# Two transformer layers on eight cores: rope tables by halves of the tokens, x's halves on two queues, and a new order of work

## The chip, the cores and the metric

One Trainium2 chip (trn2), 8 NeuronCores. All eight run the same program, each on its own sequence of 512 tokens; there is no communication. The metric is the device time of the slowest core in microseconds; lower is better.

## What is computed

Two pre-norm layers on x of shape (8, 512, 128), one sequence for each core, float32, 16 heads of 8:

```python
x = x + L0_attn(layernorm(x))   # inside: h = y + attention(ln(y)); h + silu(ln(h)@w1)*(ln(h)@w3)@w2
x = x + L0_moe(layernorm(x))    # 8 experts, top 2 by softmax of y@router: silu(y@w1[e])@w2[e], weighted
x = x + L1_attn(layernorm(x))   # local window attention plus attention to every 128th key
x = x + L1_moe(layernorm(x))    # 8 experts, top 2: y@We[e] + be[e], weighted
# attention of layer 0: q = rope(y@wq), k = rope(y@wk), causal window of 128
#   rope: o_r = x_r*cos - x_i*sin ; o_i = x_r*sin + x_i*cos, cos and sin by token and pair of dimensions
```

## The kernel before, in words

A core holds its 512 tokens as four tiles of 128 (J or j = 0..3) and two halves of 256 (H = 0, 1). The work is cut into named steps, such as `features(L,H)` (layer, half), `max(L,J,f)` or `hidden_low(H,e)` (half, expert). Each engine (PE, ScalarE, VectorE, POOL) has a function for each step that it takes part in. One long string, `ORDER`, names all 651 steps once (lines 84 to 163). Each engine runs through it and executes the steps that it knows, in that order, so an engine that waits in one step holds up all of its later steps. Semaphores carry the dependences between engines; `done(step)` is the count that a step's semaphore has reached by the order.

**Loads.** SP issues in order (lines 409 to 419): x's first and second half (128 KB each, in rows of 512 bytes), `front` (322 KB: wq, wq with swapped columns, wk, the same swapped, wv and the norms' scales of layer 0), `small`, `masks`, `indicator`, `dense`, `m1`, `m2`, `second`, `we`, `be`. ScalarE issues `ident` (64 KB), `rope` (512 KB: cos and signed sin, each 512 tokens wide) and `identh` (32 KB) (lines 743, 744).

**Start.** `half_stats` and `half_aggr` (VectorE, lines 890 to 906) make the moments of a half of x, `rstd` (POOL, line 1194) the reciprocal deviation, `norm` (VectorE, 912) the normed x, `turn_half` (PE, 428) its transposes, `features` (ScalarE, 754) the scaled features, which needs `front`. `project` (PE, 443) multiplies by wk, swapped wk, wq, swapped wq into two banks. `rope_k` and `rope_q` (VectorE, 917, 923) multiply a bank by cos and sin in one instruction, `rope(H,w)` adds the two products, `high_k`, `high_q` (ScalarE) and `low_k`, `low_q` (VectorE) split the sums into float16 pairs, and `spread` (PE, 458) lays them out by heads. `warm(n)` (PE, 727) does 10, 2, 12 and 2 matmuls on zeros (`WARM`, line 283), with which nothing is computed; the zeros are VectorE's `begin`. ScalarE's `begin` is a dummy exponential. `clear_v` (POOL) clears v and needs `small`; `base` (POOL) makes the residual's base.

**Attention.** For a tile, six `max` fills of scores give the row maxima (PE, then a reduction on VectorE), `max_high`, `max_split`, `max_rows` put them into the key rows, `exp` computes scores again and the exponential, `pv` the product with v, `recip` and `divide` (VectorE) the quotient, `out` and `residual` the output. `blocks_act`, `blocks_dve`, `blocks_pool` build the block-diagonal keys of a group of heads on three engines; `blocks_pool(L,H,3)` (line 1210) is needed by the fifth fill. Then `tile_stats`, `tile_aggr`, `rstd_tile`, `norm_tile`, `turn_tile`, `features_tile`.

**Feed-forward and experts of layer 0.** `ffn_up`, `ffn_tanh`, `ffn_silu`, `ffn_gate`, `ffn_down`, `x1`. For each half and expert e: `moe_up` (PE, 648; for half 0 and even e it waits for `split_m1(e/2)`), `moe_tanh` (ScalarE), `moe_gate` (VectorE), `hidden_high` (ScalarE), `hidden_low` (POOL, 1234), `moe_down` (PE, 666), `moe_scale` (VectorE). Weights are split into float16 pairs by POOL: `split_m1(c)` and `split_m2(c)` for two experts each, `split_we(c)` for the last stage, `bias_pair` (line 1244, needs `be`). Each split is three instructions (lines 1220 to 1222).

**The end.** `expert(j,half)` (PE), `weighed`, `joined` and `gated(j,e)` sum the experts of the last stage; SP stores tile j in the order j = 0..3, tile 3 after `gated(3,8)`, the others after `gated(j,3)` (lines 420 to 424).

Lines of the trace: L413 is the loads of x, L411 the other loads of SP, L744 ScalarE's; L898/L899 half_stats, L884 the zeros, L910 every norm, L440 turn_half, L760 features, L450 to L453 project, L733 warm, L921 and L925 the rope products, L930 their sums, L471 spread, L1220 to L1222 a split, L1237 hidden_low, L662 moe_up, L678 moe_down, L625 ffn_down, L1213 blocks_pool, L1249 to L1251 bias_pair, L1157 gated.

Of the kernel before, what the change touches and what calls it, by code (L numbers as in the profile page):

```python
# [48 lines left out]
def exp_fills(J):  # L49
# [42 lines left out]
    low_k(1) high_q(1) exp(0,0,1) max(0,1,1) exp(0,0,2) low_q(1) max(0,1,2) pv(0,0,0) spread(0,1,0) spread(0,1,1)
    spread(0,1,2) rows_act(0,1,0) rows_dve(0,1,1) max(0,1,3) rows_act(0,1,2) spread(0,1,3) max(0,1,4) split_we(0)
    blocks_act(0,1,1) pv(0,0,1) v(0,1) blocks_dve(0,1,0) max(0,1,5) rows_act(0,1,3) pv(0,0,2) blocks_act(0,1,2)
    max_high(0,1) max(0,2,0) blocks_pool(0,1,3) max_split(0,1) max(0,2,1) max_rows(0,1) recip(0,0) max(0,2,2)
    v_place(0,1) bias_pair divide(0,0) max(0,2,3) exp(0,1,0) exp(0,1,1) residual(0,0) max(0,2,4) out(0,0) max(0,2,5)
    exp(0,1,2) pv(0,1,0) tile_stats(1,0) max_high(0,2) tile_aggr(1,0) max(0,3,0) pv(0,1,1) rstd_tile(1,0)
    max_split(0,2) max(0,3,1) exp(0,1,3) exp(0,1,4) max_rows(0,2) pv(0,1,2) norm_tile(1,0) pv(0,1,3) split_m2(3)
    pv(0,1,4) recip(0,1) features_tile(0,0) divide(0,1) max(0,3,2) turn_tile(1,0) exp(0,2,0) split_m2(0)
    residual(0,1) max(0,3,3) exp(0,2,1) out(0,1) exp(0,2,2) pv(0,2,0) tile_stats(1,1) tile_aggr(1,1) max(0,3,4)  # L100
    exp(0,2,3) exp(0,2,4) max(0,3,5) rstd_tile(1,1) pv(0,2,1) max_high(0,3) pv(0,2,2) max_split(0,3) pv(0,2,3)
    norm_tile(1,1) split_m2(1) features_tile(0,1) max_rows(0,3) turn_tile(1,1) pv(0,2,4) ffn_up(0,0) recip(0,2)
    ffn_up(0,1) split_m2(2) ffn_tanh(0,0) divide(0,2) ffn_silu(0,0) ffn_up(0,2) ffn_tanh(0,1) ffn_gate(0,0)
    ffn_silu(0,1) ffn_tanh(0,2) exp(0,3,0) exp(0,3,1) ffn_gate(0,1) out(0,2) ffn_silu(0,2) split_m1(0) exp(0,3,2)
    ffn_gate(0,2) residual(0,2) ffn_down(0) tile_stats(1,2) tile_aggr(1,2) exp(0,3,3) x1(0) rstd_tile(1,2)
    exp(0,3,4) half_stats(2,0) pv(0,3,0) pv(0,3,1) half_aggr(2,0) norm_tile(1,2) pv(0,3,2) rstd(2,0) pv(0,3,3)
    pv(0,3,4) norm(2,0) turn_tile(1,2) recip(0,3) turn_half(2,0) features_tile(0,2) moe_features(0) divide(0,3)
    out(0,3) moe_low(0) route_logits(0) residual(0,3) moe_up(0,0) tile_stats(1,3) tile_aggr(1,3) moe_up(0,1)
    best(0,0) moe_tanh(0,0) rstd_tile(1,3) best(0,1) below(0,0) which(0,0) gate_exp(0,0) moe_gate(0,0) moe_tanh(0,1)
    chosen(0,0) moe_up(0,2) hidden_high(0,0) norm_tile(1,3) gate_mix(0,0) below(0,1) turn_tile(1,3) hidden_low(0,0)  # L110
    which(0,1) gate_exp(0,1) moe_gate(0,1) features_tile(0,3) moe_tanh(0,2) ffn_up(1,0) chosen(0,1) gate_sum(0,0)
    split_we(1) hidden_high(0,1) gate_recip(0,0) gate_sum(0,1) moe_down(0,0) moe_gate(0,2) ffn_tanh(1,0) ffn_up(1,1)
    gate_mix(0,1) hidden_high(0,2) gate_recip(0,1) gates(0,0) ffn_silu(1,0) ffn_up(1,2) ffn_tanh(1,1) gates(0,1)
    ffn_gate(1,0) hidden_low(0,1) moe_up(0,3) ffn_silu(1,1) ffn_tanh(1,2) moe_scale(0,0) moe_up(0,4) moe_tanh(0,3)
    hidden_low(0,2) ffn_silu(1,2) moe_down(0,1) ffn_gate(1,1) moe_tanh(0,4) ffn_gate(1,2) split_m1(2) moe_down(0,2)
    moe_gate(0,3) ffn_down(1) moe_gate(0,4) hidden_high(0,3) moe_scale(0,1) hidden_high(0,4) moe_up(0,5) x1(1)
# [1237 lines left out]
```

## Time and profile before

| | us |
|---|---|
| median of 3 runs (165.68 to 168.59) | 165.71 |
| the profiled execution, its own time | 165.43 |
| its span, from the first to the last instruction of the slowest core | 163.3 |
| spans of the eight cores | 156.3 to 163.3 |

Busy in the span of the slowest core (core 4): PE 133.9 us, VectorE 116.3, ScalarE 85.5, POOL 83.1. The profile covers one execution; its times are microseconds from the span's start. PEclk, or granted clock, is the share of full speed that TensorE was granted: 1.00 is 2.4 GHz, 0.50 is 1.2 GHz.

### The profile page before, as it was taken

The numbers are of one execution on the slowest core, as the hardware profiler recorded it, in microseconds if no ns is written. First come the engines' busy times: TensorE is split into PE (matmuls) and PEld (weight loads), VectorE is DVE, ScalarE is ACT, GpSimd is POOL, SyncE is SP. The second block draws the span as 40 slices with busy tenths as digits, with TensorE's granted clock in tenths as the row PEclk, the third lists the DMA queues.
The fourth block names the chain that finished last, engine by engine and source line by source line (L and its number), as shares of the span: only waits on it lengthen the run. The fifth ranks groups of instructions, "written<-read, shape, count | busy, mean of one in ns | idle before, by whom it ended". The sixth has DMA issues, their size and how long they took to land.

```text
span 163.3 us, 5590 instructions; the slowest of 8 cores (156.3 to 163.3 us)
## 1 busy us (share of the span) xinstructions
PE 133.9 (82%) x2300; PEld 91.8 (56%) x2300; DVE 116.3 (71%) x352; ACT 85.5 (52%) x195; POOL 83.1 (51%) x132
## 2 busy tenths in 40 slices
PE   0944999698999997683998857978999999999950
PEld 0314545355687786462987746654476578595310
DVE  3210878999868776892379988989889756487584
ACT  0004283578574544760446755994899455562420
POOL 1742049958998961696436592771013011361640
PEclk9996899999999999997599999999999999999996
DMA  6899910000000000000000000000000000000001
GB/s 120 233 157 412 345 40 0 0 4 8 6 4 4 0 4 4 0 0 0 0 4 2 0 0 4 0 4 0 4 4 4 4 4 4 0 4 20 0 16 32
DMA packets 2748, 5.93 MB, mean 36 GB/s; under 512 B 410, under 2 KB 1690, under 8 KB 2460
## 3 DMA queue, kind: packets, MB, share of 16 engines
q1 hardware_dynamic: 2292, 4.96, 10.1%
q10 hardware_dynamic: 432, 0.62, 1.9%
q8 instruction: 18, 0.29, 0.8%
q14 instruction: 6, 0.05, 0.1%
HBM read 5.32 MB, written 0.26 MB: 34 GB/s over the span
## 4 chain that ended last, share of the span: by engine, by line
PE 60%; DVE 11%; POOL 9%; DMA 6%; issue 6%; ACT 5%; SPq 1%; DVEq 0%; ACTq 0%; POOLq 0%
PE banks L585 11%; DMA in_front<-w_front 6%; PE banks L523 6%; POOL moe_hidden_pair L1237 6%; PE banks L561 5%; PE banks L678 4%; PE banks L533 3%; PE banks L662 3%; PE banks L724 3%; DVE maxima L964 2%; PE banks L471 2%; PE banks L625 2%; PE banks L733 2%; PE banks L566 2%; PE banks L543 1%
## 5 line engine op out<-in xcount | busy, mean ns | idle before, releaser
L964 DVE TENSOR_REDUCE maxima<-banks 128x3 f32<-128x480 f32 (+1 forms) x48 | 27.8, 593 | 3.5 <-PE banks L533 1.8
L816 ACT ACTIVATE probs<-banks 128x512 f32<-128x512 f32 (+1 forms) x36 | 20.0, 582 | 10.7 <-PE banks L566 6.6
L1237 POOL TENSOR_TENSOR moe_hidden_pair<-moe_hidden,moe_hidden_pair 128x512 f16<-128x512 f32 x16 | 18.5, 1162 | 12.6 <-ACT moe_hidden_pair L747 12.4
L523 PE MATMUL banks<-k_blocks,k_q_rows 96*32 96x480 f16 (+2 forms) x256 | 19.5, 304 | 1.0 <-DVE maxima L964 0.9
L1213 POOL TENSOR_SCALAR k_blocks<-k_q_rows,in_small 96x256 f16<-96x256 f16 x16 | 7.8, 500 | 21.8 <-ACT k_q_rows L747 21.8
L678 PE MATMUL banks<-m_pair,moe_hidden_pair 128*128 128x128 f16 x192 | 14.4, 231 | 3.1 <-POOL moe_hidden_pair L1237 2.3
L585 PE MATMUL banks<-probs,v_blocks 128*32 128x128 f32 (+3 forms) x448 | 16.9, 239 | 0.0
L662 PE MATMUL banks<-ft_pair,m_pair 128*128 128x256 f16 x96 | 13.1, 282 | 4.3 <-POOL m_pair L1222 3.1
L1191 POOL TENSOR_SCALAR ve<-mv 128x2 f32<-128x2 f32 (+1 forms) x16 | 3.2, 200 | 25.7 <-DVE mv L1003 18.2
L585 PE MATMUL banks<-probs,own_sum 128*32 128x128 f32 (+3 forms) x448 | 16.3, 234 | 0.0
L747 ACT ACTIVATE k_q_rows<-banks 96x512 f16<-96x512 f32 (+1 forms) x20 | 11.3, 587 | 8.0 <-PE banks L543 5.3
L678 PEld LDWEIGHTS banks<-m_pair,moe_hidden_pair 128*128 128x128 f16 x192 | 12.6, 105 | 5.1 <-DVE acc L1101 2.5
L840 ACT ACTIVATE moe_tanh<-banks 128x512 f32<-128x512 f32 x16 | 9.5, 595 | 10.0 <-PE banks L662 9.9
L1090 DVE SCALAR_TENSOR_TENSOR moe_hidden<-moe_tanh,banks 128x512 f32<-128x512 f32 x16 | 10.9, 679 | 5.3 <-ACT moe_tanh L840 4.2
L561 PE MATMUL banks<-k_q_rows,k_blocks 104*128 104x128 f16 (+3 forms) x224 | 13.7, 198 | 0.5 <-ACT k_q_rows L747 0.4
L747 ACT ACTIVATE moe_hidden_pair<-moe_hidden 128x512 f16<-128x512 f32 x16 | 10.1, 630 | 5.4 <-PE banks L678 3.9
L561 PEld LDWEIGHTS banks<-k_q_rows,k_blocks 104*128 104x128 f16 x224 | 11.7, 98 | 1.8 <-issue 0.7
L662 PEld LDWEIGHTS banks<-ft_pair,m_pair 128*128 128x128 f16 x96 | 9.1, 101 | 6.3 <-POOL m_pair L1222 3.4
L733 PE MATMUL banks<-zeros 128*128 128x512 f16 x26 | 8.9, 496 | 4.4 <-DVE zeros L884 4.4
L791 ACT ACTIVATE k_blocks<-k_q_rows,in_small 96x256 f16<-96x256 f16 x28 | 11.7, 495 | 0.0
L585 PEld LDWEIGHTS banks<-probs,v_blocks 128*32 128x32 f32 x448 | 9.9, 109 | 3.1 <-issue 0.8
L585 PEld LDWEIGHTS banks<-probs,own_sum 128*32 128x32 f32 x448 | 11.5, 111 | 0.0
(168 smaller groups left out, 306.8 us busy)
## 6 DMA issues: line engine op xcount, KB each, us to landing
in_m<-w_m SPq DMA_DIRECT2D x2, 1024.0 KB, 13.4
in_dense<-w_dense SPq DMA_DIRECT2D x1, 612.0 KB, 10.5
in_rope<-w_rope ACTq DMA_DIRECT2D x1, 512.0 KB, 6.1
in_we<-w_we SPq DMA_DIRECT2D x1, 512.0 KB, 15.4
in_second<-w_second SPq DMA_DIRECT2D x1, 328.0 KB, 14.9
in_front<-w_front SPq DMA_DIRECT2D x1, 322.0 KB, 10.5
in_masks<-w_masks SPq DMA_DIRECT2D x1, 264.0 KB, 10.4
xin<-x_dram SPq DMA_DIRECT2D x2, 128.0 KB, 5.2
```

Of the source, the lines that this page charges most:

```text
L523: pe.matmul(b[KB * j:KB * (j + 1), WIN * n0:WIN * (n0 + n)].rearrange("p (a b c) -> p a b c", a=n, c=KB), kq[0:PAIR, hg, 1, KB * qb:KB * ( ...
L561: pe.matmul(b[:, col:col + q], kd[0:ROWS, hg, PADB + kb].rearrange("p h k -> p (h k)"), kq[0:ROWS, hg, 1, P * J + q0:P * J + q0 + q], star ...
L585: mm = pe.matmul(b[KB * hg:KB * (hg + 1), P * half + q0:P * half + q0 + q], w, probs[:, n_fill % 3, col:col + q], start=(i == 0 and at == ...
L662: mm = pe.matmul(pair(2 + u % 2)[:, m], m1p[:, a, at:at + P], fp3[:, b, tok(H)], start=(n == 0), stop=(n == 2))
L678: mm = pe.matmul(bank(u % 2)[:, P * j:P * (j + 1)], hp[:, u % 2, a, m, P * j:P * (j + 1)], m2p[:, b, 2 * e + m], start=(m == 0 and n == 0) ...
L733: pe.matmul(bank(1), zeros[:, 0:P], zeros[:], start=True, stop=True)
L747: return act.activation(o, i, ACT.Copy)
L791: ins = act.activation(kd[0:PAIR, g, PADB + NBH * H:PADB + NBH * (H + 1), h, :], kq[0:PAIR, g, 0, tok(H)].rearrange("p (b k) -> p b k", k=KB),
L816: act.activation(probs[:, n_fill % 3, 0:n], bank(2 + n_fill % 2)[:, 0:n], ACT.Exp, scale=SCALE).then_inc(s_exp, 1)
L964: dve.tensor_reduce(mx[:, J, PB * f:PB * f + n], bank(n_fill % 2)[:, 0:WIN * n].rearrange("p (a b) -> p a b", a=n), AX.X, ALU.max).then_in ...
L1090: dve.scalar_tensor_tensor(hs[:, u % 2], mth[:, u % 2], 1.0, pair(2 + u % 2), ALU.add, ALU.mult).then_inc(s_hs, 1)
L1237: pool.tensor_tensor(hp[:, u % 2, 1], hs[:, u % 2], hp[:, u % 2, 0], ALU.subtract).then_inc(s_hlo, 1)
```

## The change

The rope table becomes two arrays, `rope0` (cos and sin of the first 256 tokens) and `rope1`, of 256 KB each. SP loads x's first half, `front`, `rope0` and then the rest as before. ScalarE loads `ident`, x's second half, `identh`, `rope1`. `ORDER` is written anew; all 651 steps are still there, and no step's own work changes apart from the rope table that it reads.

```diff
         def _(sp):
-            for H in range(2):
-                sp.dma_start(xin[:, til(H)], x_v[:, til(H)]).then_inc(s_xin[H], 16)
+            sp.dma_start(xin[:, til(0)], x_v[:, til(0)]).then_inc(s_xin[0], 16)
             load("front")
+            load("rope0")
             load("small")
...
         def _(act):
-            for n in ("ident", "rope", "identh"):
+            act.dma_start(IN["ident"][:], src["ident"]).then_inc(s_in["ident"], 16)
+            act.dma_start(xin[:, til(1)], x_v[:, til(1)]).then_inc(s_xin[1], 16)
+            for n in ("identh", "rope1"):
                 act.dma_start(IN[n][:], src[n]).then_inc(s_in[n], 16)
...
-        cos_sin = IN["rope"][:].rearrange("p (a t) -> p a t", a=2)
+        cos_sin = [IN[f"rope{H}"][:].rearrange("p (a t) -> p a t", a=2) for H in range(2)]
...
-                dve.wait_ge(s_in["rope"], 16)
+                dve.wait_ge(s_in[f"rope{H}"], 16)
...
-                d.mark(dve.tensor_tensor(rope_t[:, 0:2, tok(H)], pair(5), cos_sin[:, :, tok(H)], ALU.mult), "rope_k", H)
+                d.mark(dve.tensor_tensor(rope_t[:, 0:2, tok(H)], pair(5), cos_sin[H], ALU.mult), "rope_k", H)
...
 ORDER = """
-    clear_keys half_stats(0,0) warm(0) turn_half(0,0) warm(1) features(0,0) project(0,0) warm(2) high_k(0) high_q(0)
-    begin half_aggr(0,0) rstd(0,0) base(0) norm(0,0) half_stats(0,1) clear_v half_aggr(0,1) rstd(0,1) rope_k(0)
-    rope(0,0) rope_q(0) rope(0,1) low_k(0) low_q(0) norm(0,1) spread(0,0,0) spread(0,0,1) spread(0,0,2)
+    clear_keys begin warm(0) half_stats(0,0) half_aggr(0,0) half_stats(0,1) rstd(0,0) warm(1) norm(0,0)
+    half_aggr(0,1) turn_half(0,0) rstd(0,1) features(0,0) base(0) project(0,0) rope_k(0) warm(2) rope_q(0) clear_v
+    rope(0,0) rope(0,1) high_k(0) high_q(0) low_k(0) low_q(0) norm(0,1) spread(0,0,0) spread(0,0,1) spread(0,0,2)
...
-    gated(2,1) gated(3,7) gated(2,2) gated(3,8) gated(2,3)
+    gated(2,2) gated(3,7) gated(2,3) gated(3,8)
```

The rest of the order differs in some 80 lines. Read for POOL alone, from the start of the attention to the fourth expert, it is:

```
before: blocks_pool(0,0,3) split_m1(3) split_m1(1) base(1) split_we(0) blocks_pool(0,1,3) bias_pair rstd_tile(1,0)
        split_m2(3) split_m2(0) rstd_tile(1,1) split_m2(1) split_m2(2) split_m1(0) rstd_tile(1,2) rstd(2,0)
        rstd_tile(1,3) hidden_low(0,0) split_we(1) hidden_low(0,1) hidden_low(0,2) split_m1(2) hidden_low(0,3)
after:  blocks_pool(0,0,3) split_m1(3) base(1) bias_pair blocks_pool(0,1,3) split_we(0) rstd_tile(1,0)
        split_m2(3) split_m1(1) rstd_tile(1,1) split_m2(1) split_m2(0) split_m1(0) split_m2(2) rstd(2,0) rstd_tile(1,2)
        rstd_tile(1,3) hidden_low(0,0) split_m1(2) hidden_low(0,1) hidden_low(0,2) split_we(1) hidden_low(0,3)
```

On VectorE, between tile_aggr(4,3) and norm_tile(4,3), `chosen(1,2)` and `gate_mix(1,2)` are added to best, below, gates and which.

## Rows read from the trace of the kernel before

**Rows 1.** The view of the cores: span and mean granted clock, cores 0 and 4.

```profile
core 0: 156.3 us, clock 0.989
...
core 4: 163.3 us, clock 0.960
```

**Rows 2.** The chain that ended last, in order of time (start, us, what).

```profile
1.74 10.50 DMA in_front<-w_front
12.31 1.28 ACT L760
13.61 0.57 ACT features L760
```

**Rows 3.** Timeline, core 4, start: start us, us, engine, line, operation, count, [idle before].

```profile
5.68 0.60 DVE L910 TENSOR_SCALAR nrm<-xin,mv,rs 128x128 f32<-128x128 f32 x2 [1.21 <-POOL rs L1192]
...
8.67 0.63 PE L440 MATMUL banks<-in_ident,nrm 128*128 128x128 f32 x2
...
8.73 0.29 DVE L898 BATCH_NORM_STATS2 st<-xin 128x6 f32<-128x128 f32 x1 [2.44 <-DMA xin<-x_dram]
...
14.32 1.19 PE L450 MATMUL banks<-features,in_front 128*128 128x256 f32 x2 [4.16 <-ACT features L760]
...
20.21 0.83 PE L471 MATMUL banks<-k_q_pairs,in_identh 128*32 128x512 f16 x9
```

**Rows 4.** The same timeline on core 0.

```profile
10.57 0.56 ACT L760 ACTIVATE features<-banks,in_front 128x256 f32<-128x256 f32 x1
...
11.28 0.67 PE L450 MATMUL banks<-features,in_front 128*128 128x256 f32 x2 [1.46 <-ACT features L760]
...
12.50 0.69 DVE L921 TENSOR_TENSOR rope_t<-banks,in_rope 128x512 f32<-128x512 f32 x1 [4.27 <-PE banks L451]
...
13.56 0.69 DVE L925 TENSOR_TENSOR rope_t<-banks,in_rope 128x512 f32<-128x512 f32 x1
...
15.77 0.61 PE L471 MATMUL banks<-k_q_pairs,in_identh 128*32 128x512 f16 x6
```

**Rows 5.** Windows: length, busy us of PE, PEld, DVE, ACT, POOL; clock; DMA. Last row: core 0.

```profile
12.00:16.00 4.00, 1.68 (x4) 1.44 (x5) 0.00 (x0) 1.85 (x2) 1.13 (x3) 0.72 1.01 399
...
72.00:76.00 4.00, 1.05 (x8) 0.58 (x6) 2.52 (x7) 0.98 (x2) 3.92 (x5) 0.90 0.00 0
76.00:80.00 4.00, 3.81 (x30) 3.44 (x31) 1.26 (x3) 1.23 (x2) 0.40 (x2) 0.50 0.00 0
...
84.00:104.00 20.00, 15.32 (x179) 12.81 (x177) 18.13 (x59) 13.39 (x29) 12.54 (x14) 1.00 0.01 1
...
68.00:72.00 4.00, 0.91 (x8) 0.49 (x5) 2.38 (x7) 0.98 (x2) 3.90 (x5) 1.00 0.00 0
```

**Rows 6.** Timeline, core 4, around the third pair of experts.

```profile
74.98 1.15 POOL L1222 TENSOR_TENSOR m_pair<-in_m,m_pair 128x512 f16<-128x512 f32 x1
...
76.19 1.46 PE L662 MATMUL banks<-ft_pair,m_pair 128*128 128x256 f16 x6 [3.14 <-POOL m_pair L1222]
...
77.44 2.77 PE L678 MATMUL banks<-m_pair,moe_hidden_pair 128*128 128x128 f16 x24
...
80.00 2.53 PE L625 MATMUL banks<-in_dense,gt 128*128 128x128 f32 x12
...
83.03 0.83 PE L678 MATMUL banks<-m_pair,moe_hidden_pair 128*128 128x128 f16 x12
```

**Rows 7.** The page's DMA issues: size in KB, median us from issue to landing.

```profile
in_we<-w_we SPq DMA_DIRECT2D x1, 512.0 KB, 15.4
...
in_ident<-w_ident ACTq DMA_DIRECT2D x1, 64.0 KB, 2.7
```

**Rows 8.** Timeline of POOL, core 4: blocks_pool(0,1,3), and the last instruction of bias_pair.

```profile
37.33 1.86 POOL L1213 TENSOR_SCALAR k_blocks<-k_q_rows,in_small 96x256 f16<-96x256 f16 x4 [2.16 <-ACT k_q_rows L747]
...
41.39 2.12 POOL L1251 TENSOR_TENSOR be_pair<-in_be,be_high 2x1024 f16<-2x1024 f32 x1
```

**Rows 9.** Timeline, core 4: the last sum of the kernel.

```profile
160.53 0.34 DVE L1157 SCALAR_TENSOR_TENSOR a<-banks,cw,a 128x128 f32<-128x128 f32 x1
```

More of the change, by code:

```diff
@@ L92 @@
[L92 to L116, printed above, removed]
@@ L132 @@
-    hidden_low(1,6) moe_gate(1,7) moe_down(1,5) rows_act(1,0,2) rows_dve(1,0,1) spread(1,0,3) hidden_high(1,7)
-    moe_down(1,6) moe_scale(1,5) rows_act(1,0,3) hidden_low(1,7) moe_scale(1,6) blocks_act(1,0,1) blocks_dve(1,0,0)
-    moe_down(1,7) v(1,0) moe_scale(1,7) blocks_pool(1,0,3) blocks_act(1,0,2) half_stats(3,1) half_aggr(3,1)
-    max(1,0,0) max(1,0,1) rstd(3,1) v_place(1,0) norm(3,1) max(1,0,2) max(1,0,3) turn_half(3,1) features(1,1)
-    max(1,0,4) max(1,0,5) project(1,1) max_high(1,0) high(1) max_split(1,0) max(1,1,0) max_rows(1,0) low(1)
@@ L157 @@
-    expert(2,0) joined(1,4) gate_recip(1,2) weighed(1,6) gates(1,2) joined(1,5) features_tile(1,3) logits(3)
+    blocks_act(0,0,2) blocks_dve(0,0,1) turn_half(0,1) max(0,0,0) blocks_pool(0,0,3) max(0,0,1) v_place(0,0)
+    max(0,0,2) max(0,0,3) split_m1(3) features(0,1) max(0,0,4) max(0,0,5) project(0,1) max_high(0,0) base(1)
+    rope_k(1) max_split(0,0) rope_q(1) max_rows(0,0) rope(1,0) rope(1,1) max(0,1,0) high_k(1) high_q(1) exp(0,0,0)
+    low_q(1) low_k(1) max(0,1,1) exp(0,0,1) max(0,1,2) exp(0,0,2) bias_pair spread(0,1,0) spread(0,1,1)
@@ new lines @@
+    split_m2(0) ffn_silu(0,0) pv(0,2,4) ffn_gate(0,0) max_rows(0,3) ffn_up(0,1) recip(0,2) ffn_up(0,2) ffn_tanh(0,1)
+    divide(0,2) split_m1(0) ffn_silu(0,1) ffn_tanh(0,2) exp(0,3,0) ffn_gate(0,1) exp(0,3,1) ffn_silu(0,2)
+    ffn_gate(0,2) exp(0,3,2) ffn_down(0) split_m2(2) exp(0,3,3) x1(0) out(0,2) exp(0,3,4) half_stats(2,0) pv(0,3,0)
+    half_aggr(2,0) pv(0,3,1) residual(0,2) rstd(2,0) pv(0,3,2) tile_stats(1,2) tile_aggr(1,2) pv(0,3,3)
+    rstd_tile(1,2) norm(2,0) pv(0,3,4) turn_half(2,0) recip(0,3) moe_features(0) norm_tile(1,2) divide(0,3)
@@ new lines @@
+    half_stats(2,1) hidden_low(0,4) moe_down(0,3) half_aggr(2,1) moe_gate(0,5) rstd(2,1) moe_down(0,4)
+    moe_scale(0,3) hidden_high(0,5) moe_up(0,7) moe_tanh(0,6) norm(2,1) moe_tanh(0,7) hidden_low(0,5) moe_scale(0,4)
+    turn_half(2,1) moe_gate(0,6) moe_features(1) moe_gate(0,7) hidden_high(0,6) route_logits(1) moe_down(0,5)
+    moe_low(1) hidden_low(0,6) best(0,2) moe_up(1,0) best(0,3) hidden_high(0,7) which(0,2) below(0,2) which(0,3)
+    moe_up(1,1) below(0,3) moe_tanh(1,0) moe_scale(0,5) hidden_low(0,7) moe_down(0,6) gate_exp(0,2) moe_tanh(1,1)
@@ new lines @@
+    moe_gate(1,0) gate_exp(0,3) moe_down(0,7) moe_scale(0,6) hidden_high(1,0) moe_up(1,2) moe_gate(1,1)
+    hidden_low(1,0) moe_scale(0,7) moe_up(1,3) hidden_high(1,1) gate_sum(0,2) moe_tanh(1,2) moe_down(1,0)
+    hidden_low(1,1) half_stats(3,0) moe_tanh(1,3) gate_sum(0,3) half_aggr(3,0) moe_gate(1,2) rstd(3,0) moe_down(1,1)
+    moe_gate(1,3) hidden_high(1,2) moe_up(1,4) norm(3,0) moe_up(1,5) moe_tanh(1,4) chosen(0,2) turn_half(3,0)
+    chosen(0,3) gate_mix(0,2) gate_mix(0,3) features(1,0) gate_recip(0,2) hidden_low(1,2) gate_recip(0,3) gates(0,2)
@@ new lines @@
+    rows_act(1,0,3) hidden_low(1,7) moe_down(1,6) rows_dve(1,0,1) rows_act(1,0,2) moe_scale(1,6) blocks_act(1,0,1)
+    blocks_pool(1,0,3) moe_down(1,7) blocks_dve(1,0,0) v(1,0) moe_scale(1,7) blocks_act(1,0,2) half_stats(3,1)
+    half_aggr(3,1) max(1,0,0) max(1,0,1) rstd(3,1) v_place(1,0) norm(3,1) max(1,0,2) max(1,0,3) turn_half(3,1)
+    max(1,0,4) features(1,1) max(1,0,5) project(1,1) max_high(1,0) high(1) max_split(1,0) max(1,1,0) max_rows(1,0)
+    low(1) max(1,1,1) max(1,1,2) exp(1,0,0) spread(1,1,0) spread(1,1,1) spread(1,1,2) rows_act(1,1,0)
@@ L163 @@
+    gate_recip(1,3) weighed(2,6) gated(1,2) expert(3,1) joined(2,5) weighed(2,7) gates(1,3) gated(1,3) joined(2,6)
+    gated(3,0) joined(2,7) gated(3,4) gated(3,1) gated(3,5) gated(2,0) gated(3,2) gated(2,1) gated(3,3) gated(3,6)
+    gated(2,2) gated(3,7) gated(2,3) gated(3,8)
 """
```

94 lines of the change are left out of this document (50 added, 44 removed).

## The prediction

> **What bounds the kernel now.** I read the view of the cores first: eight cores run the same program, the slowest sets the time, and they are not alike: 156.3 us on core 0, 163.3 us on core 4, the other six between them [rows 1]. So I asked what separates these two. The chain that ended last, in order of time, starts with a load: the front weights take 10.50 us, then a table load of ScalarE and the features step, and the projections only after that [rows 2]. So core 4's front weights are there at 1.74 + 10.50 = 12.24. The timelines of the first 20 us show the same steps on both cores. On core 0 the features start at 10.57 and the spread (L471) at 15.77; on core 4 at 13.61 and 20.21 [rows 2 to 4]. Core 4 is thus 3.0 us late by its load. It loses 6.60 - 5.20 = 1.40 us more between features and spread, since its PE stood idle for 4.16 us before 14.32 and the granted clock was then 0.72 as a mean over 12 to 16 us, the lower level of 1.2 GHz for part of it: the first projection pair took 1.19 us, on core 0, whose PE had stood for 1.46, 0.67 [rows 3 to 5].
>
> The windows show a second weak place. From 72 to 76 us PE is busy 1.05 of 4, and from 76 to 80 it is nearly full at a granted clock of 0.50, with VectorE busy 1.26 and ScalarE 1.23 [rows 5]. The timeline says why: POOL does hidden_low(0,0), split_we(1), two hidden_low, then split_m1(2) until 76.1, and PE, idle 3.14 us, waits for just that split (moe_up(0,4)) [rows 6].
>
> So the time goes by a late start, by one wait on POOL in the mixture-of-experts stage, and by the lower clock that follows each.
>
> **The change part by part.** The sum is made on core 4 of the profiled execution: span 163.3, its own time 165.43. What is outside the span, 2.13 us, I leave alone. The median shown, 165.71, is 0.28 above that execution.
>
> *Bytes ahead of the front weights.* Before, 256 KB of x and 322 KB of weights stand on SP's queue, and beside them 64 + 512 + 32 KB on ScalarE's: 1186 KB by the time the weights have landed. After, the weights stand behind one half of x (128 KB), with the identity (64 KB) and the other half of x (128 KB) taking turns on the other queue: 642 KB. The second half of x is complete after roughly the same mix less half of the weights, 480 KB, against some 830 KB before. Scale from core 4 [rows 2, 3, 7]: the identity, issued near 0.7, landed 2.7 us later, at 3.4, with about 128 KB moved, x's second half just before 8.73 with 832 KB, the weights at 12.24. That is 134 KB/us over the first 5.3 us, 99 KB/us for the next 3.6. After: x's second half at 3.4 + 352/134 = 6.0; the weights at 3.4 + 514/134 = 7.2, or at 99 KB/us 8.6. I take 6.3 and 7.9.
>
> *The table load* (1.28 us) stood behind the weights because the first activation was the features step. With ScalarE's begin first it runs right after the four issues, at about 2.6 us, under the loads: all of it leaves the path. It is not paid a second time: before, begin came later and ran without a table load of its own.
>
> *A wait is added.* VectorE now has half_stats(0,1) ahead of norm(0,0), and the former waits for x's second half. Behind it stand norm(0,0), the transposes and the features. From that landing: 0.05 to start, 0.50 for two statistics, 0.60 for two norms, 0.1 of hand-over, 0.63 of transposes on PE, 0.05: 1.95 us [rows 3]. Features start at the later of 6.3 + 1.95 = 8.25 and 7.9 + 0.05. I take 8.5 for the slowest core, which is 13.61 - 8.5 = **5.1 us** saved (bounds: 2.9, if x's half lands no sooner than 8.7, to 5.6, at 6.0 + 1.95). The zeros are filled before x's statistics now, so the twelve warming matmuls of the start begin about 2 us sooner and end near 7.4; PE stands some 0.6 us ahead of the transposes and 1.2 behind them, like the 1.46 of core 0, after which the projections ran at the higher level [rows 3, 4]: **1.4 us** (0 to 1.4).
>
> A rule of the Trainium skill speaks against this part. "DMA: Bandwidth & Descriptors", section "Rules for kernel authors", says that spreading DMAs over SP and ACT doesn't help bandwidth since all run on the same 16 DMA engines, and saves issue time only; the section on queues, rings and completion order adds that a semaphore's write lands only after all earlier writes of that DMA engine, across its queues. The trace has the DMA share at 1.01 from 12 to 16 us [rows 5], so by that rule, the trace agrees: transfers compete, and my term rests on fewer bytes ahead, not on more bandwidth. By the tie, x's half would be counted as landed only with the weights, and the whole would be that of the first rival, 158.4 in place of 156.3.
>
> *The rope tables in two.* rope0 (256 KB) lands behind the weights. It is needed only after features and the k projection, 1.9 us after features start (10.57 to 12.50 on core 0), and 256 KB at 134 KB/us is 1.9 us: hidden, or some tenths late. rope1 is needed only with the second half's projections. Order on VectorE: both rope products stand before both sums, so the first sum no longer fits into the gap of 0.37 between the products (12.50 + 0.69 to 13.56) [rows 4]. The twelve warming matmuls end just before the spread, after as before. I take **+0.35** (0 to 0.8).
>
> *POOL's splits.* split_m1(2) now stands right behind hidden_low(0,0), and split_we(1), needed only in the last stage, two hidden_low later. On the old time axis split_m1(2) then ends one split and two hidden_low earlier than 76.13, and moe_up(0,4) runs when its bank is free: up to 3.14 us, PE's wait [rows 6]. POOL has the same work before hidden_low(0,3) as before, all in one piece. From 84 to 104 VectorE is busy 18.13 of 20 us [rows 5]: part of what is gained is spent waiting for VectorE. I take **-2.0** (0 to -3.1).
>
> *The lower clock behind that wait.* moe_down x24 took 2.77 us against 2 x 0.83, a factor of 0.6 for the same work; PE is full from 76.19 to 82.53, so 6.3 x 0.4 = 2.5 us [rows 6]. Without the idle stretch I expect most cores to keep 1.00. Core 0 had the same idle stretch (PE 0.91 busy of 4 us, 68 to 72) and kept it [rows 5]. **-2.0** (0 to -2.5).
>
> *The end.* The last two sums change places, so that tile 2 is stored while tile 3's sum (0.34) is made [rows 9]; before, the last sum released both stores. **-0.3** (-0.6 to +0.4, as two small VectorE steps of gates now stand before norm_tile(4,3)).
>
> *The rest of the order.* Outside these places I take the new order as 0 (-1.5 to +1.5). One danger: between rstd_tile(1,1) and rstd(2,0) POOL now has four splits, not three. They lie beside attention on PE; where they don't fit, up to one split is paid before the experts start.
>
> *Eight cores.* The slowest counts, and before, only core 0 of the eight had a mean clock of 0.989; the others were near core 4's 0.960 [rows 1]. That one of eight still meets a lower stretch somewhere I put at **+1.0** (0 to 2.5).
>
> Sum: -5.1 - 1.4 + 0.35 - 2.0 - 2.0 - 0.3 + 1.0 = -9.45. On the profiled 165.43 that is 156.0, on the median 156.3.
>
> **The rivals.**
> 1. *x's second half gates the start.* Its 256 rows take turns with the weights and land at about 8.7, as before; everything from norm(0,0) on waits: features at 10.6. 2.1 us dearer: 158.4. For: it is behind a wait on VectorE's queue that didn't exist. Against: 830 KB were ahead of it, now some 480. The tie of semaphores that the Trainium skill's "DMA: Bandwidth & Descriptors" states would do this.
> 2. *The wait on POOL only moves.* hidden_low(0,3) stands behind split_we(1), VectorE is nearly full in the stage behind, and the clock still falls there. Then both middle terms are nil: 160.3. For: POOL's work is the same; VectorE 18.13 of 20 us. Against: VectorE has 1.26 busy of 4 us in the stretch that fills up [rows 5].
> 3. *The front weights land no sooner.* If the DMA engines, busy throughout, are held by what eight cores read at once and not by the bytes ahead, only the table load is won: 165.71 - 1.28 + 0.35 = 164.8. For: the start of the features differs by 3 us between two cores with equal bytes ahead. Against: on core 4 each landing comes in the order of its queue, at a rate that changes little.
> 4. *Slower: the loads don't come forward with the work.* POOL does bias_pair (the last of its three instructions ends at 43.51, the first began after 37.33 + 1.86: 4.3 us [rows 8]) ahead of blocks_pool(0,1,3) now. It waits for the last load of SP's queue. The we load right ahead of it, issued near 8.4, lands 15.4 us later, at 23.8 [rows 7]; I put be at 24.5. blocks_pool would be needed at 37.33 - 6.1 = 31.2 and could start at 28.8: 2.4 us of slack. Each us of landing beyond 26.9 costs one, max scores and all behind them; from 36.4 on the kernel is slower than before, from 39.7 on by over 2%: 169.0.
>
> **How the numbers follow.** The forecast 0.51; rival 1 0.12 (158.4); rival 2 0.24 (160.3); rival 3 0.09 (164.8); rival 4 0.04 (169.0). The range 152.8 to 161.2 is the first three with their bounds: from 156.3 down by the rest of the middle terms, the eight-core term and some order; up to rival 2 and 0.9. A measurement of this kernel tells about 2% (3.3 us) from no change: faster by more 0.87, within 0.09, slower 0.04.
>
> **What would show it.** Features at about 8.5 on slow cores and no table load ahead of it; x's second half landing before 7; a granted clock of 1.00 from 12 to 20 us; no wait of PE for a split in the experts' stage, and VectorE busy over 2 of every 4 us there; 149 to 155 us of span on most cores. Wrong: VectorE's wait for x's second half ending after 8; PE waiting for POOL's hidden_low instead; a new stretch at 0.50 elsewhere.

## The result and the profile after

The changed kernel takes 156.88 us (median of 4 runs, 155.94 to 156.95), the one before on the same chip 166.3 (4 runs, 165.68 to 168.59): a ratio of 0.945, 95% interval 0.937 to 0.953. Predicted were 156.3.

The profiled execution took 156.91 us. The view of its cores, to be read against [rows 1]:

```profile
core 2: 155.0 us, clock 0.966
...
core 5: 154.3 us, clock 0.958
...
core 7: 149.9 us, clock 0.989
```

The cores still differ by over 5 us, and the slowest (155.0 us on core 2, 163.3 on core 4 before) is again one with a lower clock. Core 2's chain that ended last, in order of time, begins with x's second half, no longer with the front weights and the table load of [rows 2]:

```profile
1.18 7.56 DMA xin<-x_dram
14.57 2.73 PE banks L733 x12
```

The timeline of the start on core 2 (start, us, engine, line, operation, [idle before]; lines behind 741 are up by two, so L760 is L762):

```profile
2.25 5.30 PE L733 MATMUL banks<-zeros 128*128 128x512 f16 x12 [2.25 <-DVE zeros L886]
...
2.67 1.28 ACT L754 ACT_TABLE_LOAD   x1 [2.67 <-issue]
...
8.76 0.29 DVE L900 BATCH_NORM_STATS2 st<-xin 128x6 f32<-128x128 f32 x1 [4.02 <-DMA xin<-x_dram]
...
9.16 0.59 DVE L912 TENSOR_SCALAR nrm<-xin,mv,rs 128x128 f32<-128x128 f32 x2
...
9.90 0.41 PE L440 MATMUL banks<-in_ident,nrm 128*128 128x128 f32 x2 [2.35 <-DVE nrm L912]
...
10.35 0.56 ACT L762 ACTIVATE features<-banks,in_front 128x256 f32<-128x256 f32 x1 [6.18 <-PE banks L440]
...
11.06 0.95 PE L450 MATMUL banks<-features,in_front 128*128 128x256 f32 x2 [0.75 <-ACT features L762]
...
12.66 1.06 PE L452 MATMUL banks<-features,in_front 128*128 128x256 f32 x2
...
17.23 0.83 PE L471 MATMUL banks<-k_q_pairs,in_identh 128*32 128x512 f16 x9
```

The table load lies under the loads. What is waited for is x's second half, 8.76; from there each step follows the one before within a few tenths, as the prediction had put it, and the front weights are no longer waited for (5.9 us from issue to landing by this core's DMA issues, 10.50 on core 4 before; 4.8 to 6.5 over the eight cores, 7.5 to 10.5 before). The twelve warming matmuls now end at 7.55, PE stands 2.35 us, and the projections run at the lower level: L452 1.06. On core 7, where x's half is there at 6.30, the same rows read:

```profile
7.43 0.41 PE L440 MATMUL banks<-in_ident,nrm 128*128 128x128 f32 x2 [0.33 <-DVE nrm L912]
...
8.59 0.67 PE L450 MATMUL banks<-features,in_front 128*128 128x256 f32 x2 [0.75 <-ACT features L762]
...
13.07 0.83 PE L471 MATMUL banks<-k_q_pairs,in_identh 128*32 128x512 f16 x9
```

Over the eight cores VectorE starts on x's second half at 5.78 to 8.76, and the features at 7.81 to 10.35 (mean 8.54; 10.57 to 13.62 before, mean 12.25). Six cores keep the higher clock at the start, cores 0 and 2 don't.

The windows of core 2, in the columns of [rows 5]:

```profile
12.00:16.00 4.00, 4.00 (x14) 2.38 (x13) 2.06 (x4) 0.34 (x1) 3.59 (x5) 0.66 1.00 387
...
68.00:72.00 4.00, 3.89 (x43) 3.30 (x41) 4.00 (x10) 2.17 (x4) 3.92 (x6) 1.00 0.00 0
```

The hole of [rows 5] (PE 1.05 busy of 4, VectorE 2.52) is gone: both are full while POOL does the same splits. The timeline around the split shows why (compare [rows 6]):

```profile
67.18 1.15 POOL L1224 TENSOR_TENSOR m_pair<-in_m,m_pair 128x512 f16<-128x512 f32 x1
...
67.19 0.83 PE L678 MATMUL banks<-m_pair,moe_hidden_pair 128*128 128x128 f16 x12
...
69.38 0.82 PE L662 MATMUL banks<-ft_pair,m_pair 128*128 128x256 f16 x6
```

The split ends at 68.33, its first user (moe_up(0,4)) starts at 69.38 with no idle time ahead of it.

**Three stretches of the span.** Two marks stand in every trace: the first spreading matmul (L471) and the first pair of experts (the first L662). They cut the span of each core into start, attention and rest. The table has one profiled execution of each kernel in it. In some executions of any kernel two or more neighbouring cores stand at a mean granted clock under 0.90 and end some 10 us or more later, and the runs without such cores are called undisturbed below (of a_old_loads the table has cores 2 to 7, which had no part in it).

| us | start: mean, latest core | attention: mean | rest: least, mean | longest span |
|---|---|---|---|---|
| before | 19.1, 21.1 | 45.1 | 95.4, 97.0 | 163.3 |
| b_begin | 17.6, 19.9 | 45.2 | 95.4, 96.8 | 162.0 |
| b_warm | 17.6, 18.4 | 45.2 | 96.8, 97.3 | 161.4 |
| b_begin_warm | 15.6, 16.3 | 44.8 | 95.4, 96.6 | 157.6 |
| b_loads | 14.6, 15.1 | 45.3 | 95.4, 97.0 | 158.8 |
| b_swap | 19.9, 21.0 | 45.6 | 93.0, 93.6 | 161.6 |
| b_loads_swap | 14.4, 15.2 | 45.3 | 92.9, 93.5 | 154.3 |
| after | 14.3, 17.2 | 45.6 | 91.3, 92.1 | 155.0 |
| after_again | 14.7, 17.5 | 45.6 | 91.3, 92.4 | 156.5 |
| a_swap_back | 14.7, 17.7 | 45.1 | 95.3, 97.6 | 160.0 |
| a_old_loads | 18.1, 19.7 | 45.1 | 91.3, 92.4 | 158.0 |

Within one kernel the rest falls on few values. Before it is 95.4 and 95.5 on two cores whose granted clock is 1.00 from 60 to 95 us, 97.1 on four at 0.95, 98.2 and 98.3 on two at 0.90. So a "least" is the work without a lower clock, and the mean less the least is about what the clock costs there. b_warm is the exception: all its eight cores are at 0.95 or less from 60 to 95 us, so its 96.8 is no such least.

### The profile page after: what moved, and what is told of

Its sections match the earlier page's. It is cut to its first block, busy times and chain, and to the rows that moved or that the text cites. A ratio compares the mean times of both kernels' runs of the same rounds, so it can differ in the third digit from the quotient of the medians.

```text
span 155.0 us, 5591 instructions; the slowest of 8 cores (149.5 to 155.0 us)
## 1 busy us (share of the span) xinstructions
PE 133.6 (86%) x2300; PEld 90.9 (59%) x2300; DVE 116.2 (75%) x352; ACT 85.9 (55%) x195; POOL 82.9 (54%) x132
## 4 chain that ended last, share of the span: by engine, by line
PE 59%; DVE 12%; POOL 11%; ACT 6%; issue 5%; DMA 5%; ACTq 0%; DVEq 0%
PE banks L585 11%; POOL moe_hidden_pair L1239 7%; PE banks L523 7%; PE banks L561 6%; DMA xin<-x_dram 5%; PE banks L724 4%; PE banks L533 3%; DVE maxima L966 3%; PE banks L733 2%; PE banks L566 2%; PE banks L662 2%; DVE acc L1103 2%; PE banks L722 2%; DVE nrm L912 2%; PE banks L471 1%
## 5 line engine op out<-in xcount | busy, mean ns | idle before, releaser
L966 DVE TENSOR_REDUCE maxima<-banks 128x3 f32<-128x480 f32 (+1 forms) x48 | 27.3, 594 | 4.8 <-PE banks L533 3.4
L1239 POOL TENSOR_TENSOR moe_hidden_pair<-moe_hidden,moe_hidden_pair 128x512 f16<-128x512 f32 x16 | 18.4, 1161 | 9.2 <-ACT moe_hidden_pair L749 9.1
L523 PE MATMUL banks<-k_blocks,k_q_rows 96*32 96x480 f16 (+2 forms) x256 | 19.1, 305 | 1.4 <-DVE maxima L966 1.4
L749 ACT ACTIVATE k_q_rows<-banks 96x512 f16<-96x512 f32 (+1 forms) x20 | 11.3, 587 | 7.1 <-PE banks L543 4.9
L678 PE MATMUL banks<-m_pair,moe_hidden_pair 128*128 128x128 f16 x192 | 13.6, 224 | 1.1 <-POOL moe_hidden_pair L1239 0.6
L678 PEld LDWEIGHTS banks<-m_pair,moe_hidden_pair 128*128 128x128 f16 x192 | 11.8, 100 | 3.0 <-issue 2.3
L662 PE MATMUL banks<-ft_pair,m_pair 128*128 128x256 f16 x96 | 13.6, 289 | 0.0
L585 PEld LDWEIGHTS banks<-probs,own_sum 128*32 128x32 f32 x448 | 12.0, 110 | 0.4 <-issue 0.4
L585 PEld LDWEIGHTS banks<-probs,v_blocks 128*32 128x32 f32 x448 | 10.7, 109 | 2.5 <-issue 1.1
L983 DVE RECIPROCAL denominators<-banks 128x128 f32<-128x128 f32 x8 | 7.6, 954 | 4.7 <-PE banks L585 4.7
L1194 POOL TENSOR_TENSOR rs<-ve,minus_half 128x2 f32<-128x2 f32 (+1 forms) x16 | 10.1, 630 | 1.3
## 6 DMA issues: line engine op xcount, KB each, us to landing
in_masks<-w_masks SPq DMA_DIRECT2D x1, 264.0 KB, 10.6
```

Of the source, the lines that this page charges most:

```text
L523: pe.matmul(b[KB * j:KB * (j + 1), WIN * n0:WIN * (n0 + n)].rearrange("p (a b c) -> p a b c", a=n, c=KB), kq[0:PAIR, hg, 1, KB * qb:KB * ( ...
L585: mm = pe.matmul(b[KB * hg:KB * (hg + 1), P * half + q0:P * half + q0 + q], w, probs[:, n_fill % 3, col:col + q], start=(i == 0 and at == ...
L662: mm = pe.matmul(pair(2 + u % 2)[:, m], m1p[:, a, at:at + P], fp3[:, b, tok(H)], start=(n == 0), stop=(n == 2))
L678: mm = pe.matmul(bank(u % 2)[:, P * j:P * (j + 1)], hp[:, u % 2, a, m, P * j:P * (j + 1)], m2p[:, b, 2 * e + m], start=(m == 0 and n == 0) ...
L749: return act.activation(o, i, ACT.Copy)
L966: dve.tensor_reduce(mx[:, J, PB * f:PB * f + n], bank(n_fill % 2)[:, 0:WIN * n].rearrange("p (a b) -> p a b", a=n), AX.X, ALU.max).then_in ...
```

## The experiments

Names in b_ start from the kernel before, names in a_ from the one after. Each edit is of the order of work, of the loads or of the number of warming matmuls.

**The loads alone.** b_loads has the order of before, with the loads and the two rope arrays of after:

```diff
-            for H in range(2):
-                sp.dma_start(xin[:, til(H)], x_v[:, til(H)]).then_inc(s_xin[H], 16)
+            sp.dma_start(xin[:, til(0)], x_v[:, til(0)]).then_inc(s_xin[0], 16)
...
+            load("rope0")
...
+            act.dma_start(IN["ident"][:], src["ident"]).then_inc(s_in["ident"], 16)
+            act.dma_start(xin[:, til(1)], x_v[:, til(1)]).then_inc(s_xin[1], 16)
+            for n in ("identh", "rope1"):
```

> The order of work of before with the loads of after (x's halves on two queues, the front weights second on SP's, the rope tables in two). Theory: the front weights land 3 to 4 us sooner; in this order norm(0,0) does not wait for x's second half, so the features start near 9 (landing near 8, then the table load 1.28) in place of 13.6 on slow cores; the middle stays as it was. Time lower by 3.5 to 5 us, 0.970 to 0.979 of before. Rival (the DMA engines are held by what eight cores read, not by the bytes ahead): the landing moves by less than 1 us, and the time is 0.994 to 1.00.

Measured: 0.973 (0.966 to 0.980). Its timeline on core 0:

```profile
4.73 4.27 PE L733 MATMUL banks<-zeros 128*128 128x512 f16 x10 [4.73 <-DVE zeros L886]
...
5.78 1.28 ACT L762 ACT_TABLE_LOAD   x1 [5.78 <-DMA in_front<-w_front]
...
8.84 0.38 PE L440 MATMUL banks<-in_ident,nrm 128*128 128x128 f32 x2
...
9.26 0.56 ACT L762 ACTIVATE features<-banks,in_front 128x256 f32<-128x256 f32 x1 [2.20 <-PE banks L440]
...
9.97 0.67 PE L450 MATMUL banks<-features,in_front 128*128 128x256 f32 x2 [0.32 <-ACT features L762]
```

The table load starts when the front weights have landed: 5.78 here and 5.78 to 7.85 over the eight cores, 12.31 on core 4 before [rows 2]. Even in the old order the table load is hidden, behind the warming matmuls, which start late (at 4.73) and hold the transposes back to 8.84 here and to 9.35 on the latest core. All cores then start alike (features 9.02 to 9.83) and at the higher clock. The front weights land 4.5 to 6.6 us after their issue over the eight cores, 7.5 to 10.5 before, so rival 3 is out.

**The table load alone.** b_begin moves one step, `begin`, to the front of before's order (ScalarE's table load and VectorE's zeros):

```diff
-    clear_keys half_stats(0,0) warm(0) ...
-    begin half_aggr(0,0) ...
+    clear_keys begin half_stats(0,0) warm(0) ...
+    half_aggr(0,0) ...
```

> The kernel before, with only the step begin moved ahead of the first statistics: ScalarE's table load (1.28 us) runs under the loads, and the zeros are filled 2 us sooner. Theory (the table load stood on the path of every core): the features start right at the landing of the front weights, and the time falls by 1.3 us, to about 0.992 of before. If PE, which now ends its first warming matmuls sooner and stands longer before the projections, falls to the lower clock on more cores, the gain is eaten: 0.995 to 1.005. Rival (the start is bound by something else than ScalarE's chain): 1.00.

Measured: 0.999 (0.994 to 1.004), so the 0.992 of the table load is not there, and the second case, 0.995 to 1.005, is. Features start right with the landing of the front weights. Core 0:

```profile
12.11 0.56 ACT L760 ACTIVATE features<-banks,in_front 128x256 f32<-128x256 f32 x1 [8.46 <-DMA in_front<-w_front]
...
12.82 1.19 PE L450 MATMUL banks<-features,in_front 128*128 128x256 f32 x2 [5.63 <-ACT features L760]
...
18.69 0.61 PE L471 MATMUL banks<-k_q_pairs,in_identh 128*32 128x512 f16 x6
```

PE has stood for 5.63 us, and the spreading comes 6.58 behind the features, not 5.20 as on core 0 before [rows 4]. In this execution seven of eight cores ran L452 at 1.06, before four. Yet not all of the gain is lost: in the table the start is 1.5 us shorter than before's in the mean, and over all twelve runs the mean span of a core is 159.6 us at a granted clock of 0.961, before on that chip 160.1 at 0.966 (17 runs). So a mean core keeps 0.6 of the 1.28 us, and the slowest one nearly nothing (163.1 for 163.4). That the clock takes the rest is tried by b_begin_warm and b_warm (before, table load where it was), which fill PE's gap:

```diff
-        WARM = (10, 2, 12, 2)
+        WARM = (10, 18, 12, 2)
```

> b_begin with 18 instead of 2 warming matmuls (16 x 0.22 = 3.5 us) between the transposes and the projection. Theory: taking the table load off the path gave nothing because TensorE then stood 3 to 5 us ahead of the projection, which ran at the lower clock (L452 at 1.06 in place of 0.59). Kept busy to 10.1, it runs the projection at 0.59 and the spreading starts 5 us behind the features and not 7: ratio 0.988, within 0.982 to 0.993, with the granted clock at 1.00 up to the spreading. Rival: the time went elsewhere (the features of after have to wait for more matmuls, or the first stage is bound by VectorE): 0.995 to 1.002, whatever the clock shows.

> Before with 18 instead of 2 warming matmuls at the same place, the table load where it was. Theory: the clock alone; front lands as late and the table load of 1.28 us follows it, so that TensorE stands 1.5 to 3 us ahead of the projection all the same. Where that is enough to lower the clock, nothing changes (1.00); where it isn't, 1.4 us come back: 0.991. In between lies 0.991 to 1.000, and b_begin_warm is below this one by the 1.28 us of the table load (0.008). Rival: the warming matmuls delay what stands behind them: over 1.003.

b_begin_warm on core 0, where the weights landed at about 11.1:

```profile
6.47 4.05 PE L733 MATMUL banks<-zeros 128*128 128x512 f16 x18
...
11.10 0.56 ACT L760 ACTIVATE features<-banks,in_front 128x256 f32<-128x256 f32 x1 [7.46 <-DMA in_front<-w_front]
...
11.81 0.67 PE L450 MATMUL banks<-features,in_front 128*128 128x256 f32 x2 [1.29 <-ACT features L760]
...
16.29 0.83 PE L471 MATMUL banks<-k_q_pairs,in_identh 128*32 128x512 f16 x9
```

5.19 us from features to spreading, and on all eight cores the projections are at the higher level. The start is 2.0 us shorter than b_begin's in the mean and 3.6 on the latest core; the longest span falls from 162.0 to 157.6. Not all of that is the clock: in the mean of the cores the front weights land 8.1 us after issue here and 8.9 in b_begin, which is 0.8 of the 2.0. From features to spreading it is 5.7 us in place of 6.9: 1.2 us for the clock. b_warm's start, 1.5 us shorter than before's, is 0.7 of weights that land sooner (8.4 for 9.1 us) and 0.8 from features to spreading; 0.4 is given back in attention and rest, where now all eight cores meet a lower clock and not six.

The whole times say less. b_begin_warm's five undisturbed runs took 159.61 to 166.06, median 163.29, b_warm's six 162.8 to 165.33, median 163.47; before on that chip took 162.51 to 168.11, median 166.25 (11 runs). By the medians that is 0.982 and 0.983, by the fastest runs 0.982 and 1.002, and there is no interval for any of the four. So 0.991 to 1.000 for b_warm is neither confirmed nor refuted, and the rival of b_begin_warm, 0.995 and above, is unlikely but not excluded. Clearer are the spans of the cores in all undisturbed runs, each against before on the same chip (b_begin's is another than that of the two others):

| us | mean span of a core | span of the slowest core, mean of the runs |
|---|---|---|
| b_begin | -0.6 | -0.3 |
| b_warm | +0.2 | -2.0 |
| b_begin_warm | -2.1 | -2.8 |

The table load alone gives a mean core 0.6 us, the filled gap alone nothing, both together 2.1: what the table load frees is kept where PE's gap is filled, and mostly lost where it is not. The extra matmuls alone help the slowest core and not the mean: in the profiled execution the spans of b_warm lie within 1.9 us, those of before within 7.

**The splits exchanged alone**, on before (b_swap) and, back again, on after (a_swap_back):

```diff
-    split_we(1) hidden_high(0,1) gate_recip(0,0) ...
+    split_m1(2) hidden_high(0,1) gate_recip(0,0) ...
...
-    hidden_low(0,2) ffn_silu(1,2) moe_down(0,1) ... split_m1(2) moe_down(0,2)
+    hidden_low(0,2) ffn_silu(1,2) moe_down(0,1) ... split_we(1) moe_down(0,2)
```

> The kernel before, with split_m1(2) and split_we(1) changed in place and nothing else. Theory of the prediction (PE's 3.1 us wait for the split, and the lower clock behind it, go): no wait of PE for a split in the experts' stage, clock near 1.00 from 76 to 84 us on most cores, time lower by 4 us, 0.976 of before. Rival (the wait only moves, since POOL's work ahead of hidden_low(0,3) is the same and VectorE is nearly full behind): 0.990 to 1.00, and PE waits for hidden_low.

> The kernel after with the change of place of split_m1(2) and split_we(1) undone. Theory: PE waits some 3 us for the split again before moe_up(0,4), and the clock falls behind it on most cores: 3 to 4 us longer than after, 0.963 to 0.969 of before. Rival (in the new order POOL's chain through the experts is what counts, and it has the same work either way): within 1 us of after, 0.945 to 0.951.

b_swap: 0.978 (0.970 to 0.985). a_swap_back: 0.982 (0.978 to 0.987) of before, where after itself, run beside it, had 0.955 (0.947 to 0.963); that is 0.0275 x 165.76 = 4.6 us. The old wait is back, in the timeline of core 4:

```profile
72.12 1.15 POOL L1224 TENSOR_TENSOR m_pair<-in_m,m_pair 128x512 f16<-128x512 f32 x1
...
73.33 0.83 PE L662 MATMUL banks<-ft_pair,m_pair 128*128 128x256 f16 x6 [3.65 <-POOL m_pair L1224]
```

Per stretch: in before's order the least rest falls by 95.4 - 93.0 = 2.4 us, which is what is kept of a wait of 3.1, and the mean by 3.4; the other 1.0 is clock. In the new order, against after_again, it is 4.0 and 5.2. PE's wait for POOL's hidden_low from 55 to 95 us, to which rival 2 had the wait moving, is 0.9 to 1.3 us on the cores of b_swap, 1.3 before and 0.3 to 0.6 in after. Rival 2 is out.

> The kernel after, unchanged, as the base for the three others on the same chip: 0.945 of before, within 0.937 to 0.953.

This run repeats after unchanged, on another chip: 157.56 to 158.55 where undisturbed.

**Both parts, and nothing of the remaining new order** (b_loads_swap is b_loads with b_swap's exchange):

> The order of before with the two splits exchanged, and the loads of after. Theory: the gains of the loads (ratio 0.9731 alone) and of the exchanged splits (0.9776 alone) add, since they lie in stages 50 us apart and each moves what is behind it by the same amount: 0.951, within 0.945 to 0.957, which is as good as after, so that all the rest of the new order is worth 1 us or less. Rival: the new order carries a part of its own (the middle and the last stage were written for each other), and this kernel stands over 1% above after: 0.957 to 0.965.

156.33 us (156.22 to 156.41, six runs). Before had there a median of 166.25 and a fastest run of 162.51, so the ratio lies between 0.940 and 0.962, around the 0.951 expected, and has no interval. The time is no longer than after's, 156.88 and some 158, but those were taken on two other chips. The view of its cores:

```profile
core 3: 152.6 us, clock 0.997
...
core 6: 154.3 us, clock 0.980
```

The spans run only from 151.6 to 154.3. The table says what the remaining order does: where no clock is lost, the rest is 1.6 us shorter in after (91.3 against 92.9), the attention 0.3 longer in the mean. But after's latest core starts the spreading 2.0 us later (17.2 against 15.2), and on one core of each of its two traces attention takes over 49 us. Windows of core 5 of after:

```profile
28.00:32.00 4.00, 2.29 (x126) 1.60 (x117) 4.00 (x7) 2.60 (x7) 2.69 (x4) 1.00 0.02 4
32.00:36.00 4.00, 3.68 (x33) 2.08 (x30) 2.54 (x6) 2.65 (x6) 2.89 (x5) 0.50 0.00 0
36.00:40.00 4.00, 4.00 (x68) 2.74 (x69) 2.39 (x8) 1.23 (x3) 1.08 (x3) 0.50 0.01 4
```

PE was busy for 2.29 of 4 us, then the clock stood at 0.50 for some ten; that core's attention took 49.8, those of the others 44.3 to 45.6. The gain of the new order exists and is lost on whichever core starts late or meets such a stretch, and the slowest core sets the time.

**The old loads in the new order** (a_old_loads):

> After with the loads of before (one table of cosines and sines, x's halves behind one another on SyncE's queue), its order kept, table load ahead of everything included. Theory: the loads are worth 4 us or more in this order too, since x's second half then lands later and front gates the features at 10 to 12 us: ratio to before 0.974, within 0.968 to 0.982. Rival: the new order needs the new loads (VectorE has both halves of x ahead of the first norm, the table is waited for by both), and without them it is slower still: 0.983 to 1.00.

Its two undisturbed runs of eight took 157.6 and 157.82. In the profile of it the features start at 8.70 to 12.01, the spreading 3.8 us later in the mean than in after, attention and rest are as in after. Core 7, with the features at 8.70, ended at 151.9; cores 4 to 6, at 11.3 and more, at 156.4 to 158.0. So at the start the new loads are worth 3.8 us in the mean and 2.5 on the latest core (19.7 for 17.2). At the end that is not shown: 157.6 and 157.82 are 0.95 of before's median and 0.97 of its fastest run, where 0.968 to 0.982 was expected, and no longer than after's undisturbed runs on another chip (157.56 to 158.55). The rival, 0.983 and above, is not what they show; what the loads are worth to the slowest core in this order stays open.

**x's second half out of the way** (a_norm_first):

```diff
-    clear_keys begin warm(0) half_stats(0,0) half_aggr(0,0) half_stats(0,1) rstd(0,0) warm(1) norm(0,0)
-    half_aggr(0,1) ...
+    clear_keys begin warm(0) half_stats(0,0) half_aggr(0,0) rstd(0,0) warm(1) norm(0,0)
+    half_stats(0,1) half_aggr(0,1) ...
```

> The kernel after, with half_stats(0,1) moved behind norm(0,0) on VectorE, so that the first half's norm does not wait for x's second half. Theory (this added wait is what the features of every core wait for now): the features start at the landing of the front weights or at the end of the first 12 warming matmuls and the transposes, whichever is later, near 8; on cores where x's second half came at 7.3 to 8.8 they start 1 to 2 us sooner, and the slowest core gains 0.5 to 1.5 us: 0.936 to 0.942 of before, where the kernel after has 0.945. Rival (the front weights land with x's second half anyway, since both queues take turns on the same engines): 0.945, the features then waiting for the weights.

Inconclusive in time: three undisturbed runs of 155.67, 156.86 and 158.38, and none of after on that chip. In the trace features start at 6.87 to 8.09 and the spreading at 12.07 to 14.97, 2.3 us earlier than in after on the latest core; but attention took 49.6 and 48.5 us on two cores, and the longest span was 154.9. The wait on VectorE is shown to cost 1.1 us at the start (features at 7.48 in the mean for 8.54); its worth at the end is not shown.

**POOL relieved** (a_pool_free): split_m1(2) ahead of rstd_tile(1,3), where POOL stood idle for 3.76 us, and split_we(1) behind rstd(3,1). a_both is that with a_norm_first's edit.

```diff
+ ... tile_stats(1,3) split_m1(2) moe_up(0,1) ...
- ... gate_sum(0,0) split_m1(2) gate_sum(0,1) ...
- ... ffn_gate(1,2) split_we(1) moe_down(0,2) ...
+ ... rstd(3,1) split_we(1) v_place(1,0) ...
```

> The kernel after with both splits taken off POOL's chain: split_m1(2) ahead of rstd_tile(1,3), where POOL stood idle for 3.76 us, and split_we(1) behind rstd(3,1), with POOL's idle time of the second attention around it. Theory (the chain of after goes through POOL from hidden_low(0,0) on, with both splits of 2.3 us in it): hidden_low(0,1) comes 2.3 us sooner and hidden_low(0,3) up to 4.7; VectorE and PE, at 3.9 of 4 us each there, give back some: 1 to 3 us shorter than after, 0.927 to 0.939 of before. Rival (VectorE and PE bound the experts' stage, POOL only fills it): within 0.5 us of after, 0.942 to 0.948.

> The kernel after with both splits off POOL's chain and with half_stats(0,1) behind norm(0,0). If both waits bound it one behind the other, the gains add up: 1.5 to 4 us shorter than after, 0.921 to 0.936 of before. If the sooner start is lost again on the way (loads of the experts' weights that come no sooner, or a lower clock), it is that of the kernel with the splits alone, to 0.5 us.

No gain: the undisturbed runs of a_pool_free took 157.87 and 158.42, like after on the same chip (157.56 to 158.55), and a_both has no undisturbed run; four of its cores, in the profile, span 149.5 to 150.6, where the best of after is 149.5. The 1 to 3 us expected are not there, and the rival, VectorE and PE as the bound, fits. The windows of a_pool_free's core 0, at full clock:

```profile
60.00:72.00 12.00, 11.60 (x121) 10.37 (x121) 11.27 (x38) 7.90 (x17) 7.10 (x9) 1.00 0.01 3
72.00:84.00 12.00, 9.01 (x106) 7.55 (x104) 11.53 (x36) 7.50 (x16) 8.44 (x9) 1.00 0.00 1
```

VectorE is busy for 22.8 of 24 us, POOL for 15.5, and the rest of that core is 91.4, as after's 91.3. The chain of after passes through POOL's hidden_low (two pieces of over 2 us in its list), yet PE waits for them 0.6 us in all: POOL is in the chain beside a full VectorE, not ahead of it.

## Why the prediction was right, and where it missed

The time, 156.88 for 156.3, and the mechanisms of both large gains held: the weights land sooner with fewer bytes ahead, and the wait for the split goes. The closeness of the number is in part luck: the start was forecast too large and what lies behind it too small, and the two errors, 3.15 and 2.0 us, cancel in large part. Slowest core against slowest core (core 4 before, core 2 after):

- Up to the spreading: 20.21 - 17.23 = **3.0** us. Forecast were 5.1 + 1.4 - 0.35 = 6.15.
- Behind it: (163.3 - 20.21) - (155.0 - 17.23) = **5.3** us. Forecast were 4.0 + 0.3, less 1.0 for eight cores: 3.3.

*Bytes ahead.* On core 2 the front weights landed at 1.22 + 5.9 = 7.1, sooner than the 7.9 that I had taken. The features' mean is 8.54, the forecast's 8.5; but 8.5 was meant for the slowest core, and there it was 10.35. The step that failed is x's second half at 6.3: it lands at 5.8 to 8.8 with the same bytes ahead on every core. A rate scaled from one core of one trace can't tell this spread, which was to be seen before (features 10.57 to 13.62). On core 2 rival 1 came true, on that core alone: the half lands as late as 8.74 (8.7 in the rival) and features start at 10.35 (10.6).

*The rule on queues.* The Trainium skill, "DMA: Bandwidth & Descriptors", "Rules for kernel authors", says that more issuing queues add no bandwidth. The trace agrees, with a DMA share of 1.00 from 12 to 16 us after and 1.01 before [rows 5]; what moved is who lands first. From what the Trainium skill says of completion order in "DMA: Bandwidth & Descriptors", "Queues, rings and completion order", the prediction had also worked out that x's half would be counted as landed only with the weights. That went further than the section, which speaks of the writes that a DMA engine has made earlier. On five cores the two do land within 0.4 us of one another, but on cores 1 and 5 the half is 0.5 and 1.3 us sooner (5.8 and 6.0 against 6.3 and 7.3), and on core 2 it is 1.6 us later (8.7 against 7.1). So the half is not tied to the weights in this trace, and such a tie does not explain core 2's late start; why its half came last stays open.

*Table load.* Off the path, as said; alone it changes the time by nothing clear of noise (0.999), with PE idle behind it and the projections at the lower clock on seven of eight cores. The forecast had the clock as a term of its own, and it holds on six cores of eight. That 1.00 would be seen from 12 to 20 us is wrong for cores 0 and 2 (0.66 from 12 to 16 on core 2). The warming matmuls end at 7.1 and 7.6 on cores 7 and 2, too early for a half that lands at 8.76. The 0.6 us of idle time forecast ahead of the transposes was 2.35.

*The splits.* -2.0 for the wait, -2.0 for the clock. Measured: 2.4 and 1.0 on before, 4.0 and 1.2 on after. The wait was undersized, and the bound of 3.14 us too low: in the new order PE waits 3.46 to 3.65 for the split without the exchange, and the least rest is 4.0 longer.

*The clock behind it.* Oversized: the exchange gave back 1.0 to 1.2 us in the mean. The 2.0 was read from core 4, one of two cores at 0.90 over 60 to 95 us; the four at 0.95 had less to win, and three cores of after still have a stretch at the lower clock within 75 to 84 us.

*The rest of the order.* 0, within ±1.5. Measured by b_loads_swap against after: -1.6 in the rest for a core that meets no lower clock, and about nothing for the slowest, on different chips.

*Rope tables and end.* On core 2 VectorE's first rope product starts at 12.98, 0.12 us behind the projection that it waits for (L451), so the table was there. Neither term was tried by itself.

*Rival 4.* POOL's rows of core 2 answer [rows 8]:

```profile
29.46 2.18 POOL L1253 TENSOR_TENSOR be_pair<-in_be,be_high 2x1024 f16<-2x1024 f32 x1
35.36 1.83 POOL L1215 TENSOR_SCALAR k_blocks<-k_q_rows,in_small 96x256 f16<-96x256 f16 x4 [3.72 <-ACT k_q_rows L749]
```

bias_pair ended at 31.64, and POOL then stood 3.72 us until its rows came: more slack than the 2.4 estimated.

*Eight cores.* +1.0 was a guess at something that the runs show to be larger: the latest start is 2.9 us behind the mean in after (2.1 before), and one core loses 4 us in attention.
